# Routed expert results: added to the tokens' sums in DRAM by indirect scatters, in place of stored results that are gathered later

**Trace summary.** One profiled execution on the slowest core, in us unless ns is written; L12 is line 12 of the kernel. 1 busy time (PEld: TensorE's weight loads), 2 busy tenths in 40 slices (PEclk: granted clock), 3 DMA queues, 4 the chain that ended last, 5 costly groups with the idle time before them and its releaser, 6 DMA issues. The chain is left out here.

```text
span 1492.2 us, 26999 instructions
## 1 busy us (share of the span) xinstructions
PE 1372.7 (92%) x9990; PEld 813.0 (54%) x9990; DVE 967.4 (65%) x2055; ACT 791.0 (53%) x1293; POOL 704.6 (47%) x500
## 2 busy tenths in 40 slices
PE   4999999899999999987897898999999789999998
PEld 2445555569999999752222232232333467773488
DVE  2467776643333333248878899898997699956632
ACT  3365655734444444335665666767765577863110
POOL 1026777760000000366687898894334588971000
PEclk9999999999999999999999999999999999999999
DMA  9747747366777777544343344344332321004034
GB/s 296 275 169 252 273 142 223 101 191 181 228 233 230 231 228 219 151 129 129 97 127 105 114 135 129 101 134 140 99 99 61 108 60 44 15 1 93 1 93 136
DMA packets 207606, 215.38 MB, mean 144 GB/s; under 512 B 23269, under 2 KB 164709, under 8 KB 207476
## 3 DMA queue, kind: packets, MB, share of 16 engines
q1 hardware_dynamic: 199284, 196.81, 43.1%
q0 software_dynamic: 8192, 16.86, 3.6%
HBM read 168.54 MB, written 45.07 MB: 143 GB/s over the span
## 5 line engine op out<-in xcount | busy, mean ns | idle before, releaser
L1466 ACT ACTIVATE c_AH<-c_S 128x2048 f32<-128x2048 f32 x128 | 240.6, 1879 | 146.7 <-PE c_S L1336 146.1
L1500 DVE TENSOR_TENSOR c_AH<-c_AH,c_A 128x2048 f32<-128x2048 f32 x128 | 291.9, 2286 | 27.1 <-ACT c_AH L1466 26.8
L1275 POOL DMA_INDIRECT G<-ys,slots x102 | 206.6, 2025 | 60.9 <-DVE x L1510 32.8
L827 ACT ACTIVATE a_A<-a_DG,a_A 128x256 f32<-128x256 f32 (+1 forms) x192 | 93.6, 526 | 206.2 <-PE a_DG L694 205.0
L1363 PE MATMUL c_DG<-c_AH,c_ones 128*32 128x512 f32 x1024 | 139.0, 615 | 22.3 <-DVE c_AH L1500 22.1
L547 POOL DMA_INDIRECT rows<-a_S,a_slots x128 | 134.0, 1047 | 48.9 <-issue 38.1
L574 POOL DMA_INDIRECT a_A<-ys,slots x16 | 16.4, 1025 | 291.7 <-DMA ys<-a_A 287.1
L1336 PE MATMUL c_S<-c_Q,c_K 32*128 32x512 f32 x928 | 132.7, 641 | 9.4 <-ACT c_AH L1466 6.4
L1349 PE MATMUL c_YA<-c_AH,c_XT 128*32 128x512 f32 x1024 | 132.4, 594 | 0.3 <-DVE c_XT L1564 0.3
L665 PE MATMUL a_AG<-a_A,x 128*128 128x512 f32 x256 | 114.1, 599 | 5.1 <-DVE a_Z L908 5.1
L694 PE MATMUL a_DG<-a_A 128*128 128x256 f32 (+1 forms) x336 | 99.7, 420 | 7.2 <-ACT a_A L827 6.0
(11 more groups left out here) (397 smaller groups left out, 2573.9 us busy)
## 6 DMA issues: line engine op xcount, KB each, us to landing
a_A<-in_dram SPq DMA_DIRECT2D x72, 578.0 KB, 3.9
a_A<-in_dram SPq DMA_DIRECT2D x32, 1024.0 KB, 9.7
c_A<-in_dram SPq DMA_DIRECT2D x128, 256.0 KB, 2.6
a_A<-rows SPq DMA_DIRECT2D x71, 129.0 KB, 3.2
ys<-a_A SPq DMA_DIRECT2D x71, 128.0 KB, 2.2
a_X<-in_dram SPq DMA_DIRECT2D x8, 512.0 KB, 12.5
a_R<-in_dram SPq DMA_DIRECT2D x8, 512.0 KB, 5.0
stream<-a_R SPq DMA_DIRECT2D x8, 512.0 KB, 9.9
```

Of the source, the lines that this page charges most:

```text
L827: act.activation(hT[g % 2][:, f, 0:size(g)], up_bank(g, f)[:, 0:size(g)], ACT.Gelu, bias=w_of(g)[:, F_N + f:F_N + f + 1]).then_inc(h_ready, 1)
L1275: pool.indirect_dma_start(Gt[k][:, t, :], None, ys, bass.IndirectOffsetOnAxis(ap=slots[:, k, T * i + t:T * i + t + 1], axis=0), bounds_che ...
L1466: act.activation(AH[g % UNITS][:, :, :], S[:, :, :], ACT.Sigmoid, scale=HD ** -0.5).then_inc(att_ready, 1)
L1500: dve.tensor_tensor(ah[:, :, :], ah[:, :, :], A[g % ADJ_BUFS][:, :].unsqueeze(1).to_broadcast([P, HEADS, HALF]), ALU.mult).then_inc(ah_dve, 1)
```

**Timings so far.**

- median of 3 runs: 1492.72 us (1491.94 to 1496.6)
- profiled execution, own time: 1493.89 us
- its span: 1492.2 us
- TensorE (PE) busy: 1372.7 us, 92%
- VectorE (DVE) busy: 967.4 us, 65%
- ScalarE (ACT) busy: 791.0 us, 53%
- GpSimd (POOL) busy: 704.6 us, 47%

**Reference program.**

```python
# x: [8, 1024, 128]; 8 experts of width 512, each token goes to 2 of them
def _L0_ffn_ref(x, Wr, W1s, b1s, W2s, b2s, W1p, b1p, W2p, b2p):
    shared = gelu(x @ W1s + b1s) @ W2s + b2s
    rw = softmax(x @ Wr, axis=-1)
    topw, topi = top_k(rw, 2)
    topw = topw / sum(topw, axis=-1, keepdims=True)
    mask = sum(one_hot(topi, 8) * topw[..., None], axis=-2)
    h = gelu(einsum('bsd,edf->bsef', x, W1p) + b1p)
    priv = einsum('bsef,efd->bsed', h, W2p) + b2p
    routed = einsum('bsed,bse->bsd', priv, mask)
    return shared + routed

x = x + _L0_gnn_ref(layernorm(x), adj, ...)
x = x + _L0_ffn_ref(layernorm(x), ...)
x = x + _L1_gnn_ref(layernorm(x), adj, ...)   # attention, reads x
x = x + _L1_ffn_ref(layernorm(x), ...)
```

**Patch.** Routed results are added into the sums by the DMA.

`ys`, `kept` and the first stream are gone; the tokens' rows, the shared results and the routed results all meet in one DRAM tensor `sums`, which has 6 x 256 spare rows behind it. The table rows get one more column, the number of their token. For each routed group VectorE makes the targets from it (rows of padding go to a spare row), and GpSimd sends the group's two tiles of 128 rows with an indirect DMA that adds. A group's scatters wait for the landing of those of the group before. The last seven shared groups load the tokens' rows after all scatters have landed. In the attention stage the gathers, the additions of pairs and the stores to `kept` are gone, the normalisation of X is done by ScalarE for all graphs but the first, the small products mean x rstd move from GpSimd to VectorE, and some steps move by one or two places.

```diff
+        def wait_out(engine, g):
+            before = [p for p in range(g % NY, g + 1, NY) if is_routed(p) == is_routed(g)]
+            if is_routed(g):
+                engine.wait_ge(y_sent[g % NY], 16 * RT * len(before))
+            else:
+                engine.wait_ge(y_stored[g % NY], 16 * len(before))
...
-            for g in range(LEADING, GROUPS):
-                if is_routed(g):
-                    store_y(g)
...
+            for g in range(LEADING + ROUTED - NY, LEADING + ROUTED):
+                wait_out(sp, g)
+            sp.dma_start(x0[:, :, :], tiled(mid_rows[0:N, :])).then_inc(x0_loaded, 16)
+            for g in range(LEADING + ROUTED, LEADING + ROUTED + 3):
+                load_mid(g)
...
         @block.gpsimd
-            for u in range(NY):
-                pool.wait_ge(y_stored[u], 16 * len(range(u, last + 1, NY)))
-            for m in range(2 * T):
-                k, t = divmod(m, T)
-                pool.indirect_dma_start(pair[k][:, t, :], None, ys, ...).then_inc(gathered, 16)
...
+            pool.wait_ge(mid_stored, 16 * B)
+            for g in range(max(LEADING - NY, 0), LEADING):
+                wait_out(pool, g)
+            for g in range(LEADING, LEADING + ROUTED):
+                pool.wait_ge(y_ready, g + 1)
+                if g > LEADING:
+                    wait_out(pool, g - 1)
+                for t in range(RT):
+                    pool.indirect_dma_start(
+                        sums, bass.IndirectOffsetOnAxis(ap=targets[g % NY][:, t:t + 1], axis=0),
+                        Y[g % NY][:, t, :], None, bounds_check=sums_limit, compute_op=ALU.add).then_inc(y_sent[g % NY], 16)
...
         @block.tensor   # front stage
             for g in range(4, GROUPS):
                 up(g)
                 if is_routed(g + 1):
                     row_transposes(g + 1)
+                if g == GROUPS - 2:
+                    pe.wait_ge(x0_done, 1)      # and the transposes of x0
...
+                if g == GROUPS - 1:
+                    pe.wait_ge(next_loaded, 48) # and the products for q0, k0
...
                 down(g - 1)
...
         @block.vector   # read_y(g)
             if g >= NY:
-                dve.wait_ge(y_stored[u], 16 * (g // NY))
+                wait_out(dve, g - NY)
...
             if is_routed(g):
+                dve.tensor_tensor(targets[u][:, :], rows_of(g)[:, :, D + 1], spare_rows[:, u, :], ALU.min)
...
         @block.vector   # attention stage
-            def add_pair(i):
-                dve.wait_ge(gathered, 256 * i + 256)
-                dve.tensor_tensor(Gt[0][:, :, :], Gt[0][:, :, :], Gt[1][:, :, :], ALU.add).then_inc(pair_ready, 1)
-
-            def add_x(i):
-                dve.wait_ge(pair_ready, i)
-                dve.wait_ge(x_loaded, 16 * i)
-                dve.tensor_tensor(X[:, :, :], X[:, :, :], Gt[0][:, :, :], ALU.add).then_inc(x_ready, 1)
...
+            def offset_x(i):
+                dve.wait_ge(norm_in.rstd_ready, i)
+                wait(dve, xn_ready, 2 * i - 2)
+                dve.tensor_tensor(xshift[:, :], norm_in.mean[(i - 1) % 2][:, :], norm_in.rstd[(i - 1) % 2][:, :],
+                                  ALU.mult).then_inc(xshift_ready, 1)
```

More of the change, by code:

```diff
@@ L34 @@
 BLOB = F_N + FT + FT * D + D
-ROW = D + 1
+ROW = D + 2
 CAP = TOK + G
@@ L170, in _, with front_stage @@
             pool.wait_ge(zeroed, 2)
-def front_stage(nc, x_in, x_mid, xT_all, sums, rows, ys, kept, adjT, W_t, b_t, W_h, theta, Wr, blobs, ident, results, x0, W3, Gt, xnT, spare, carry, next_w, gathered,
-                sent, done_sems):
+def front_stage(nc, x_in, sums, xT_all, rows, adjT, W_t, b_t, W_h, theta, Wr, blobs, ident, x0, W3, Gt, xnT, spare, carry, next_w,
+                y_sent, sent, done_sems):
     with ExitStack() as ctx:
@@ L223, in front_stage @@
         slots = sb("slots", [P, 2, TILES], u32)
-        place_f, move, step_up = sb("place_f", [P, 2, TILES]), sb("move", [P, 2, TILES]), sb("step_up", [P, E_N])
         zero = sb("zero", [P, ROW])
+        spare_i, spare_rows = sb("spare_i", [P, NY, RT], i32), sb("spare_rows", [P, NY, RT])
+        token_i, token = sb("token_i", [P, TILES], i32), sb("token", [P, TILES])
+        targets = [sb(f"targets{u}", [P, RT], u32) for u in range(NY)]
         def carve(u, start, shape):
@@ L234, in front_stage @@
         b2s = Ws[:, BLOB - D:BLOB]
-        pair = [carve(2, BLOB + 2 * FT * GS + k * T * D, [T, D]) for k in range(2)]
         xT = [carve(0, u * GS, [GS]) for u in range(3)]
@@ L345, in front_stage @@
         half = lambda h: slice(h * HALF, (h + 1) * HALF)
-        mid_rows = x_mid.rearrange("b n d -> (b n) d")
+        mid_rows = sums[0:TOK, :]
+        x_mid = mid_rows.rearrange("(b n) d -> b n d", b=B)
+        def wait_out(engine, g):
[4 more added lines that the diff above has]
+                engine.wait_ge(y_stored[g % NY], 16 * len(before))
         @block.sync
@@ L383, in _ @@
             load_adj(1)
-            sp.wait_ge(consts, 10)
+            sp.wait_ge(consts, 13)
             for e in range(E_N):
@@ L402, in load_lead, with load_xT @@
                 sp.dma_start(mid_of(g), tiled(mid_rows[bass.ts(g, GS), :])).then_inc(lead_loaded[g], 16)
-            def load_shared(g):
-                s = shared_of(g)
-                i, part = divmod(s, N // GS)
+            def load_xT(g):
+                i, part = divmod(shared_of(g), N // GS)
                 if g >= 3:
@@ L410, in load_shared, with load_mid @@
                 sp.dma_start(xT[g % 3], xT_all[i, :, bass.ts(part, GS)]).then_inc(xs_loaded[g % 3], 16)
+            def load_mid(g):
+                s = shared_of(g)
                 if g >= 3:
                     sp.wait_ge(y_read, g - 2)
-                sp.wait_ge(mid_stored, 16 * (i + 1))
+                sp.wait_ge(mid_stored, 16 * (s // (N // GS) + 1))
                 sp.dma_start(Rr[g % 3], tiled(mid_rows[bass.ts(s, GS), :])).then_inc(mid_loaded[g % 3], 16)
@@ L464, in _ @@
             for g in range(3):
-                load_shared(g)
+                load_xT(g)
+                load_mid(g)
             sp.wait_ge(xn_ready, B)
@@ L513, in _ @@
-            sp.wait_ge(x0_kept, 16)
+            for g in range(LEADING, LEADING + ROUTED):
+                if is_routed(g + NW):
+                    load_w(g + NW)
+                if is_routed(g + NR):
+                    load_rows(g + NR)
+                if not is_routed(g + 3):
+                    load_xT(g + 3)
+            for g in range(LEADING + ROUTED - NY, LEADING + ROUTED):
+                wait_out(sp, g)
+            sp.dma_start(x0[:, :, :], tiled(mid_rows[0:N, :])).then_inc(x0_loaded, 16)
@@ L514, in _ @@
+            for g in range(LEADING + ROUTED, LEADING + ROUTED + 3):
+                load_mid(g)
+            for k, w in enumerate(next_w):
+                sp.dma_start(W3[:, k, :], w).then_inc(next_loaded, 16)
+            for g in range(LEADING + ROUTED, GROUPS):
+                if g + 3 < GROUPS:
+                    load_xT(g + 3)
+                    load_mid(g + 3)
+                store_y(g)
             sp.wait_ge(next_loaded, 48)
-            for u in range(NY):
-                sp.wait_ge(y_stored[u], 16 * len(range(u, GROUPS, NY)))
+            for g in range(GROUPS - NY, GROUPS):
+                wait_out(sp, g)
@@ L532, in _ @@
             pool.memset(zero[:, :], 0.0).then_inc(consts, 1)
-            pool.wait_ge(consts, 9)
+            pool.iota(token_i[:, :], pattern=[[P, TILES]], base=0, channel_multiplier=1).then_inc(consts, 1)
+            pool.iota(spare_i[:, :, :], pattern=[[G, NY], [P, RT]], base=TOK, channel_multiplier=1).then_inc(consts, 1)
+            pool.wait_ge(consts, 11)
             pool.memset(keep[:, :, 0:1], 0.0).then_inc(consts, 1)
+            pool.memset(zero[:, D + 1:D + 2], float(4 * TOK)).then_inc(consts, 1)
             n1.power(pool, power, 1, 1)
@@ L567, in _ @@
                 scatter(i, range(16))
-            last = LEADING + ROUTED - 1
-            pool.wait_ge(results_ready, 1)
-            for u in range(NY):
-                pool.wait_ge(y_stored[u], 16 * len(range(u, last + 1, NY)))
-            for m in range(2 * T):
-                k, t = divmod(m, T)
[L574 to L590, removed]
+            pool.wait_ge(mid_stored, 16 * B)
+            for g in range(max(LEADING - NY, 0), LEADING):
+                wait_out(pool, g)
+            for g in range(LEADING, LEADING + ROUTED):
+                pool.wait_ge(y_ready, g + 1)
[5 more added lines that the diff above has]
+                        Y[g % NY][:, t, :], None, bounds_check=sums_limit, compute_op=ALU.add).then_inc(y_sent[g % NY], 16)
             n2.power(pool, power, B, 0)
-            gather_second(range(2, SECOND))
         @block.tensor
@@ L715, in _ @@
             pe.wait_ge(w_loaded, 80)
-            pe.wait_ge(consts, 10)
+            pe.wait_ge(consts, 13)
             for i in range(B):
@@ L751, in _ @@
                     row_transposes(g + 1)
-                down(g - 1)
```

(136 more changed lines are left out.)

52 lines of the change are left out of this document (16 added, 36 removed).

**Estimate beforehand.** The prediction took a serial chain of adding scatters on GpSimd to bound the routed part, 5.35 against TensorE's 3.77 us per group. Sum: 1492.7 + 112 (chain) - 10 (front stage's end) - 7 (attention) = 1588 us, range 1510 to 1660.

**Effect.** Slower: a run takes 11.4% more time than it did.

The changed kernel takes 1664.14 us (median of 8 runs, 1661.25 to 1666.83) against 1493.63 us beside it (8 runs): 1.1137 times as long, 95% interval 1.1121 to 1.1152, or 170.5 us more. The profiled execution's span is 1663.8 us.

What follows compares the result with a forecast made beforehand.

Steps and rivals of the forecast that it cites:

- That a serial chain replaces TensorE as the bound: Routed part: GpSimd's serial scatters set the pace at 5.35 us per group, against TensorE's 3.77.
- The six result buffers only delayed it: Routed part: the six result buffers were said only to delay the moment when TensorE feels the chain; no size given.
- nobody waited for a store: Routed part before the change: 71 groups store one every 3.77 us, TensorE always busy, with no waits for a store.
- The length of the chain, 5.35 us: Routed part, per group: 0.97 + 0.31 + 0.97 + 2.6 + about 0.2, plus 0.3 for adding; +112 us over 71 groups.
- the adding: Routed scatters: reading the destination first was put at 0.3 us per group, an estimate without a row.
- the wait: Routed part, GpSimd: the wait in each group's chain was put at about 0.2 us.
- the landing: Routed part: 2.6 us per group, from the routing part's plain scatters, counted from the end of the instruction.
- The two instructions and the step between them: Routed part, GpSimd: two scatters of 0.97 us each with 0.31 us between them, per group.
- Ten microseconds back at the end of the front stage: Last seven shared groups: TensorE does two or three while the chain drains, with first-graph work between; about 10 us gained.
- Seven microseconds from attention: Attention: VectorE loses two 1.22 us additions for each of seven graphs, 17 us; 7 counted because TensorE is nearly as full.
- The way to the other side: Routed part: landing 2.3 us from instruction start, group 3.6 us, hidden under TensorE's 3.77; 1476 us; faster by over 0.3%: 0.08.

**Why the prediction had the direction right and the size too small.**

The prediction was 1588 us with a range of 1510 to 1660; measured were 1664 us.

The main cause, outright: a routed group's two adding scatters may start only when those of the group before have landed. That makes a serial chain of 6.63 us per group on GpSimd where TensorE needs 3.77, and over 71 groups it adds 204 us. With each result buffer adding to a tensor of its own and the wait gone, the same scatters took 3.74 us per group and the kernel 1457 us; with two tensors in turn and the wait one group further back, 3.81 us and 1466 us. In both runs the tensors are never brought together, so neither is a kernel that could be used as it is.

**That a serial chain replaces TensorE as the bound: right.** TensorE, busy without a gap before, was busy 208 of the 300 us from 400 to 700 us. The six result buffers only delayed it. That nobody waited for a store in the kernel before was true of the engines that set the pace; GpSimd did wait for the stores, once, 287.1 us, before its gathers. The wait cannot simply be dropped while all groups add into one tensor: in the Trainium skill, "DMA: Bandwidth & Descriptors", section "Rules for kernel authors", an accumulating DMA reads its destination and writes it later, and an update that lands in between is lost. No run here shows such a loss.

**The length of the chain, 5.35 us: the step that failed.** It was too short by 1.28 us per group, and the terms that were mis-sized are the adding, the wait and, with a smaller error, the landing. The two instructions and the step between them were put at 2.25 us and took 3.44 (the second scatter starts 1.89 us after the first and takes 1.55). Landing after the end of the second instruction was put at 2.6 us and the adding at 0.3; together they took 2.43. The wait was put at 0.2 us and took 0.76. The sum is 6.63 us (means over the groups), and the routed part took 204 us more where 112 were forecast.
- The adding. I put its price on the landing, and it sits in GpSimd's instruction: 1.55 us in place of 0.97, twice per group, 1.16 us. After the end of its instruction an adding scatter landed no later than a plain one (2.43 and 2.61 us). With plain scatters in the same chain the kernel took 1590 us, 74 less.
- The wait. From the landing to the next group's first scatter it is 0.76 us, and 0.75 with plain scatters; 0.2 had no row behind it.
- The landing. I took it from scatters of another stage, 2.6 us, and counted it from the wrong end: the profile counts it from the start of the instruction. Counted so, 2.6 would have been 1.6 after the end, but beside the expert weights' traffic a plain scatter took 3.8 us in the median. With the weights' loads cut from 578 to 64 KB per group the landing of a group's second adding scatter fell from 3.98 to 3.28 us and the kernel by 52 us. The two errors, wrong origin and wrong stage, nearly cancelled (2.6 used, 2.43 measured after the end). That was luck.

The Trainium skill, "DMA: Bandwidth & Descriptors", section "Anatomy of one DMA", gives about 2.0 us of fixed cost plus bytes over 436 GB/s for a DMA from GpSimd, most of it the receipt of the write. By that, 64 KB would take about 2.15 us, an estimate from the page. The median of 2.6 us of the plain scatters in the routing part is near it; the 3.8 us of a plain scatter beside the weights' traffic is not, and the measurement decides.

**Ten microseconds back at the end of the front stage: wrong, 0.** TensorE did begin three of the seven shared groups ahead, but the inputs of the fourth were queued behind the wait for the last scatters, and it idled 37.17 us, then had the second products of five groups to do. From the last routed result to the first attention product it was 56.2 us against 55.9.

**Seven microseconds from attention: the gain was 32.7.** I counted VectorE's additions, 17 us, and held the gathers to be harmless. Put back alone, the additions cost the stage 2.3 us (441.0 to 443.3). With GpSimd's gathers and the wait for them put back as well it was 459.5 us, 16.2 more. The trace of the kernel before had hints of it: in that stage VectorE waited 12.9 us for gathered rows, and one wait of 9.2 us stood behind a power that GpSimd computed between gathers. The 14.2 us that are left lie in the new order of steps, the normalisation by ScalarE, the stores to `kept` that are gone, or in that these work together; no run separates them, and this stays open. The granted clock may be part of it: from the first product to the last it was 0.98 before, 1.00 in the changed kernel and 0.99 with the gathers back, and TensorE was busy 431, 424 and 429 us for the same work.

The three errors add up to the miss: 92 us more from the chain, 10 not won at the end of the front stage, 26 more won in attention, 76 us between 1588 and 1664. The attention stage hid more than a quarter of what the chain had been undersized by.

**The way to the other side**, a chain hidden at 3.6 us, needed a landing of 2.3 us from the issue, no wait after it and a free addition. The landing that counted took 3.98 us, the wait 0.76, and the addition 0.58 us per scatter.

**What to carry to other kernels.**

Before a chain of dependent DMAs is put in place of independent ones, write down one link in full (all issue instructions, landing of the last, the wake-up) and compare it with the period of the engine that sets the pace. Take the landing from transfers in the same stretch, beside the same traffic, count it from the issue, and take that of the transfer that the wait is for, not the median of all. If the link is longer than the period, keep two in flight, with two destinations: here 6.63 us per group became 3.81, the cost of joining the two tensors left out. A single destination split so that neighbours are independent might do the same; it was not tried.

And read an engine that is said to be off the path by who waits for its products: 16 of the 33 us gained in attention were gathers, and the waits for them, that I had counted as free.

**What the runs showed of the hardware.**

- An indirect scatter of 128 rows of 512 B costs GpSimd 1.55 us if it adds in DRAM and 0.97 us if it writes. From the end of that instruction to the landing there was no such difference beside the same kind of traffic (2.43 us adding, 2.61 us writing, second scatter of a group), and 0.75 us more passed before GpSimd's next scatter started.
- An adding scatter also loads the DMA engines more. Queue q0 from 400 to 700 us, first the changed kernel and then the one with plain scatters (packets, MB, share of 16 engines):

```profile
q0 software_dynamic: 12937, 5.89, 17.1%
```

```profile
q0 software_dynamic: 3179, 6.50, 5.7%
```

  In that time 90 adding and 99 plain scatters ran, so a row took 0.171 x 16 x 300 / (90 x 128) = 0.071 us of an engine when adding and 0.057 x 16 x 300 / (99 x 128) = 0.022 us when written: 3.3 times as much, and in packets of about 455 B where the plain ones had 2 KB. The figure is not a constant: counted the same way a row took 0.079 us with no chain and 0.090 us with the weights' loads cut to 64 KB per group. Without the chain this brought the engines to 97% busy at 220 GB/s, where the kernel before moved as much at 72% (219 GB/s, 500 to 600 us).
- The granted clock of TensorE was 0.89 of full speed from 400 to 700 us, a mean of stretches at its upper level (2.4 GHz) and at its lower (1.2 GHz), with TensorE idle 92 of the 300 us in gaps of up to 3.8 us, and 1.00 where it had no gap. It did not set the time there: GpSimd, which set the pace, waited for VectorE's results only 7.1 us in the whole chain.
